# Routed expert layer: second projection as three float16 products, and a new order around it

## The chip, the cores and the metric

The kernel runs on one core of a Trainium2 chip. The metric is the device time of one launch in microseconds. A core has the engines PE (TensorE, matrix products), DVE (VectorE), ACT (ScalarE) and POOL (GpSimd), and SP (SyncE), which here issues the transfers of the stage in question. Each engine works through its own list of instructions in order, and semaphores tie the lists together. A difference of 0.2%, some 12 us, is what a measurement of this kernel can tell from no change.

## The reference

Sixty-four sequences of 128 tokens with 128 features go through four pairs of an attention layer and a feed-forward layer, each behind a layernorm, scaled by tanh of a gate and added to x. The change is in the second feed-forward layer, where each token goes to two of eight experts:

```python
def _L1_ffn_ref(x, Wg, W1, W3, W2):     # 8192 tokens, D = 128, F = 512, E = 8
    xf = x.reshape(-1, Dd)
    logits = xf @ Wg
    top_v, top_i = jax.lax.top_k(logits, TOP_K)          # TOP_K = 2
    top_w = jax.nn.softmax(top_v, axis=-1)
    h1 = jnp.einsum('nd,edf->enf', xf, W1)
    h3 = jnp.einsum('nd,edf->enf', xf, W3)
    y = jnp.einsum('enf,efd->end', jax.nn.silu(h1) * h3, W2)
    ...
    out = jnp.sum(sel * top_w[:, :, None], axis=1)       # sel: y of the two chosen experts
```

## The kernel before

x stays in SBUF for the whole launch (`x_res`). Eight stages run one after another with a barrier between them: l0_xattn, l0_ffn, l1_xattn, l1_ffn, l2_xattn, l2_ffn, l3_xattn, l3_ffn. The change is in `l1_ffn`, which has three parts.

`route_tokens` (tiles named l1r) takes the tokens in 16 groups of 512. For each group DVE normalizes, PE turns and multiplies by Wg, DVE picks two experts for each token and computes a row number for each choice (`slots`), and POOL sends the normalized token to these rows of an array in DRAM (`l1_rows`, in the trace `l_rows`) with eight indirect transfers. `fetch` on ACT copies the turned tokens out of PSUM (`xT`). In the first groups the first weights W1 and W3 of all experts are split too: ACT writes the float16 value of 64 x weight (`round_weights`, L1013), DVE the float16 remainder (`split_weights`, L1036). W2 is loaded once, in float32 (`w2`). At the end DVE writes `table`: for each of 40 tiles of 512 rows its first row and its expert.

`run_experts` (tiles named l1e) goes through these 40 tiles. For tile n:

- SP (`load`): two reads of `table` into registers (L1169, L1170), then three transfers: x_in (the 512 rows), parts (the expert's split W1 and W3), down_w (its W2). Ahead of each is a wait for the user of the same buffer two tiles before: for parts the last up, for down_w down (`s_y`). Then `store` of tile n-3. SP's list is written out in full, in this order: x_in, parts, down_w of tile n, store of n-3, then x_in of n+1.
- PE `turn` (L1201): four float32 transposes of x_in into one PSUM bank.
- ACT `high` and DVE `low`: turned tokens as float16 xhi and remainder xlo.
- PE `up`(t), t = 0 to 3 (L1215): six float16 products of 512 columns, three into a bank of h1, three into a bank of h3. There are two banks of each, so up(t) waits for the silu and the gate of up(t-2).
- ACT `silu_` (L1247) and DVE `gate` (L1273): silu(h1) times h3 gives `gated`, four tiles of 128 x 512 float32.
- PE `down` (L1226): 16 float32 products of 128 columns. In each of four column blocks of y four are added up.
- ACT `fetch` (L1254) copies y to `y_out`, and `store` writes it over the tile's own rows.

`combine` (l1c) then gathers the two rows of each token and adds them to x, weighted by `route`, which also holds the factor that undoes the scale of 64.

The order on each engine is set by a list of steps with lags, one list for each engine. In round r each step is run for tile r minus its lag. On PE, before:

```python
steps = [(lambda it: up(it, 0), 2), (lambda it: up(it, 1), 2), (down, 3), (turn, 1),
         (lambda it: up(it, 2), 2), (lambda it: up(it, 3), 2)]
```

So in the round in which the ups are those of tile n, down is that of n-1 and turn that of n+1.

## Time and profile before

| what | value |
|---|---|
| median of 3 runs | 5848.63 us (5847.92 to 5850.41) |
| profiled execution, its own time | 5845.47 us |
| its span | 5843.6 us |
| granted TensorE clock, mean | 0.923 of full speed |
| PE, DVE, ACT, POOL busy, whole span | 84%, 72%, 47%, 36% |
| routing l1r | about 1673 to 1905 us of the span |
| expert tiles l1e | about 1905 to 2298 us |
| combine l1c | about 2298 to 2460 us |

The span is cut into stages by barriers, so a stage's own rows tell what bounds it. A busy PE is not PE at its peak, because its products are pipelined: their records overlap, and the distance from one start to the next tells how fast they go.

### The profile page before, as it was taken

The page shows a single profiled execution, that of the slowest core. Times are in us where ns is not written, and L with a number is a line of the kernel's source. Part 1 is how long each engine was busy: PE and PEld are TensorE (multiplying, and loading weights), DVE is VectorE, ACT ScalarE, POOL GpSimd, SP SyncE. Part 2 cuts the span into 40 slices and gives each one's busy share as a digit, 9 for nine tenths or more (in the row PEclk, how much of TensorE's full clock was granted, in tenths as well). Part 3 has the DMA queues.
Part 4 walks back from the last instruction along what each step waited for, and adds up shares of the span by engine and source line. Part 5 has one row for each costly group of instructions (what it writes and reads, how often), then busy time and mean ns, then how long its engine had stood idle before and what let it go on. Part 6 is the DMA issues. An engine that isn't in the chain of part 4 may idle for free. (4 is left out here: it accounts for less than half of the span.)

```text
span 5843.6 us, 134152 instructions
## 1 busy us (share of the span) xinstructions
PE 4882.0 (84%) x40251; PEld 3691.1 (63%) x40251; DVE 4188.7 (72%) x10467; ACT 2757.5 (47%) x5756; POOL 2105.6 (36%) x2536
## 2 busy tenths in 40 slices
PE   7888998999942996088879998888888799998898
PEld 5666567888842564066657665777776577776544
DVE  7887775777765332288876767888887699997544
ACT  4554674555520332055555544555554355554344
POOL 3332000011037001643333336777776633333300
PEclk9998998999975998599989998999999899998988
DMA  0000500000011343100000000000000000000000
GB/s 33 2 2 21 230 0 16 5 5 5 5 59 43 131 139 102 48 3 2 2 13 1 0 0 9 0 0 0 0 0 6 7 2 2 2 2 6 1 13 16
DMA packets 113844, 136.89 MB, mean 23 GB/s; under 512 B 45016, under 2 KB 88216, under 8 KB 108956
## 3 DMA queue, kind: packets, MB, share of 16 engines
q1 hardware_dynamic: 105504, 118.30, 6.1%
q0 software_dynamic: 8192, 16.79, 1.0%
q8 instruction: 72, 1.18, 0.1%
q14 instruction: 76, 0.62, 0.0%
HBM read 44.85 MB, written 58.72 MB: 18 GB/s over the span
## 5 line engine op out<-in xcount | busy, mean ns | idle before, releaser
L1881 POOL TENSOR_TENSOR l3a_probs<-l3a_probs,l3a_later 128x512 f32<-128x512 f32 x256 | 320.7, 1283 | 4.9 <-DVE l3a_total L2069 4.9
L1867 POOL TENSOR_TENSOR l3a_keys<-l3a_kT,head 128x2048 f32<-128x2048 f32 x64 | 230.5, 3601 | 232.5 <-ACT l3a_kT L1994 232.5
L1296 POOL DMA_INDIRECT l1c_rows<-l_rows,l1f_slots x128 | 122.2, 955 | 443.8 <-PEq L1288 403.3
L359 POOL TENSOR_TENSOR l0x_keys<-l0x_kT,head 128x1232 f32<-128x1232 f32 x64 | 145.1, 2268 | 354.7 <-ACT l0x_kT L446 354.7
L359 POOL TENSOR_TENSOR l2x_keys<-l2x_kT,head 128x1232 f32<-128x1232 f32 x64 | 145.1, 2267 | 321.1 <-ACT l2x_kT L444 321.1
L1929 PE MATMUL l3a_scores<-l3a_keys,l3a_qT 128*128 128x512 f32 x512 | 256.5, 604 | 4.2 <-POOL l3a_keys L1867 4.2
L166 POOL TENSOR_TENSOR l1x_ve<-l1x_mv,eps 128x1 f32<-128x1 f32 x64 | 12.3, 191 | 656.1 <-DVE l1x_mv L158 656.1
L294 PE MATMUL l3a_po<-l3a_vals,l3a_probsT 128*128 128x32 f32 x2048 | 248.1, 269 | 0.1
L294 PEld LDWEIGHTS l3a_po<-l3a_vals,l3a_probsT 128*128 128x128 f32 x2048 | 247.1, 192 | 0.4 <-ACT l3a_probsT L275 0.4
L250 ACT ACTIVATE l3a_probs<-l3a_probs 128x512 f32<-128x512 f32 x256 | 161.7, 632 | 180.5 <-DVE l3a_probs L241 175.5
L1367 POOL TENSOR_TENSOR l2f_hid<-l2f_prod,l2f_route 128x512 f32<-128x512 f32 x128 | 152.2, 1194 | 255.3 <-DVE l2f_prod L1514 242.2
L273 ACT ACTIVATE l0x_hiT<-l0x_turned 77x512 f16<-77x512 f32 x256 | 147.4, 592 | 158.1 <-PE l0x_po L294 126.9
L273 ACT ACTIVATE l2x_hiT<-l2x_turned 77x512 f16<-77x512 f32 x256 | 147.3, 592 | 151.3 <-PE l2x_po L294 127.6
L1215 PE MATMUL l1e_h<-l1e_xhi,l1f_parts 128*128 128x512 f16 x640 | 205.1, 382 | 9.7 <-DVE l1e_gated L1273 8.2
L273 ACT ACTIVATE l3c_hiT<-l3c_turned 77x512 f16<-77x512 f32 x256 | 150.5, 588 | 106.7 <-PE l3c_po L294 104.2
L280 DVE SCALAR_TENSOR_TENSOR l1x_loT<-l1x_turned,l1x_hiT 77x512 f16<-77x512 f32 x256 | 168.8, 679 | 44.2 <-ACT l1x_hiT L273 44.1
L1867 POOL TENSOR_TENSOR l3c_keys<-l3c_kT,head 128x1232 f32<-128x1232 f32 x64 | 144.0, 2251 | 156.2 <-ACT l3c_kT L1994 156.2
L280 DVE SCALAR_TENSOR_TENSOR l0x_loT<-l0x_turned,l0x_hiT 77x512 f16<-77x512 f32 x256 | 170.1, 683 | 41.5 <-ACT l0x_hiT L273 39.6
L280 DVE SCALAR_TENSOR_TENSOR l2x_loT<-l2x_turned,l2x_hiT 77x512 f16<-77x512 f32 x256 | 170.1, 683 | 38.2 <-ACT l2x_hiT L273 36.4
L808 ACT ACTIVATE l0f_relu<-l0f_h,l0f_route 128x512 f32<-128x512 f32 x256 | 158.0, 687 | 83.5 <-DVE l0f_route L847 44.3
L1273 DVE TENSOR_TENSOR l1e_gated<-l1e_h,l1e_silu 128x512 f32<-128x512 f32 x160 | 110.7, 692 | 115.8 <-ACT l1e_silu L1247 115.8
L1929 PE MATMUL l3c_scores<-l3c_keys,l3c_qT 128*128 128x308 f32 x512 | 191.3, 455 | 1.0 <-POOL l3c_keys L1867 1.0
(520 smaller groups left out, 17315.5 us busy)
## 6 DMA issues: line engine op xcount, KB each, us to landing
l_rows<-l0f_zeros SPq DMA_DIRECT2D x34, 1024.0 KB, 25.9
l1f_parts<-l1f_split SPq DMA_DIRECT2D x40, 512.0 KB, 3.6
l1e_x_in<-l_rows SPq DMA_DIRECT2D x40, 256.0 KB, 2.8
l1f_down<-l1f_w SPq DMA_DIRECT2D x40, 256.0 KB, 2.4
l_rows<-l1e_y_out SPq DMA_DIRECT2D x40, 256.0 KB, 2.7
l1f_w<-in_L_W SPq DMA_DIRECT2D x16, 256.0 KB, 3.2
out_x<-x_res SPq DMA_DIRECT2D x16, 256.0 KB, 2.0
x_res<-in_x SPq DMA_DIRECT2D x1, 3840.0 KB, 12.6
```

The costliest lines, as they stand in the source:

```text
L250: act.activation(v, v, ACT.Exp, scale=self.scale).then_inc(self.s_exp, 1)
L273: act.activation(self.hiT[c % 2][:, :], src, ACT.Copy, scale=SPLIT_EXP).then_inc(self.s_fetch, 1)
L280: dve.scalar_tensor_tensor(self.loT[c % 2][:, :], self.ps_turn[c % 2][0:self.keys, :], SPLIT_EXP, self.hiT[c % 2][:, :], ALU.mult, ALU.sub ...
L294: last = pe.matmul(out_of(h), p[c % 2][:, cols], v, start=(i == 0), stop=(i == len(products) - 1))
L359: pool.tensor_tensor(keys[it.par][:, :, :], kT[it.par][:, :].unsqueeze(1).to_broadcast([P, HEADS, KEYS]), g.head8[:, :].unsqueeze(2).to_br ...
L808: act.activation(relu[e][:, :], ps_h[e][:, :], ACT.Relu, scale=rt.w[it.par][:, j, e:e + 1]).then_inc(s_relu, 1)
L1215: last = pe.matmul(bank[:, :], parts[p][:, w, f], x[p][:, :], start=(k == 0), stop=(k == 2))
L1296: pool.indirect_dma_start(rows[p][:, k * P:(k + 1) * P], None, g.xs[:, :], bass.IndirectOffsetOnAxis(ap=slots[:, it.b * CHOICES + k:it.b * ...
L1367: pool.tensor_tensor(hid[k % 2][:, :].rearrange("p (e m) -> p e m", m=M), prod[k % 2][:, :].rearrange("p (e m) -> p e m", m=M), rt.w[it.pa ...
L1867: pool.tensor_tensor(keys[it.par][:, :, :, :], kT[it.par][:, :, :].unsqueeze(2).to_broadcast([P, J, G4, T]), g.head32[:, :].unsqueeze(1).u ...
L1881: pool.tensor_tensor(v, v, later[:, :].unsqueeze(1).to_broadcast([P, 4, T]), ALU.mult).then_inc(s_masked, 1)
L1929: pe.matmul(scores[c][:, 0:G4 * T], qT[it.par][:, c, :], keys[it.par][:, c, :, :].rearrange("p h t -> p (h t)"), start=True, stop=True).th ...
```

## The change

Down is done in float16, by three products in place of one. With gated = ghi + glo and 64 x W2 = whi + wlo, all four in float16, y is ghi x whi + ghi x wlo + glo x whi. For this:

- `split2` holds both parts of W2 for all experts. ACT writes the first in one instruction of 128 x 4096 in routing, behind the third group's function, DVE the second behind the fourth group's choice. The transfer down_w now reads from `split2`: 2 x 512 float16 in each partition, where it was 512 float32.
- `gate` takes over the factor 1/64^2 of h3, so `route` keeps only 1/64, that of W2.
- ACT gets `round_gated`(t), gated to ghi, DVE gets `gated_rest`(t), the remainder glo, t = 0 to 3.
- `down` waits for the last glo in place of the last gated, and has 48 products in place of 16.
- On PE, turn and up(2) now stand ahead of down.

SP's program keeps its order and its waits.

```diff
@@ route_tokens, ScalarE
+                    if isinstance(it.b, int) and it.b == 2:
+                        act.wait_ge(s_w2, 16)
+                        act.activation(split2[:, :, 0, :], w2[:, :, :], ACT.Copy, scale=SPLIT).then_inc(s_w2hi, 1)
@@ route_tokens, VectorE
+                    if isinstance(it.b, int) and it.b == 3:
+                        dve.wait_ge(s_w2hi, 1)
+                        dve.scalar_tensor_tensor(split2[:, :, 1, :], w2[:, :, :], SPLIT, split2[:, :, 0, :], ALU.mult, ALU.subtract)
...
-                    dve.tensor_scalar(one[:, :], one[:, :], g.gates[:, 5:6], SPLIT ** -2, ALU.mult, ALU.mult)
+                    dve.tensor_scalar(one[:, :], one[:, :], g.gates[:, 5:6], 1.0 / SPLIT, ALU.mult, ALU.mult)
@@ run_experts, SyncE
-                    sp.dma_start(down_w[p][:, :], w2[:, bass.ds(e, 1), :].rearrange("p o f -> p (o f)")).then_inc(s_down_w[p], 16)
+                    sp.dma_start(down_w[p][:, :, :], split2[:, bass.ds(e, 1), :, :].rearrange("p o k f -> p (o k) f")).then_inc(s_down_w[p], 16)
@@ run_experts, TensorE
-                    pe.wait_ge(s_gated, nth(it, FT))
+                    pe.wait_ge(s_glo, nth(it, FT))
                     pe.wait_ge(s_down_w[p], loads(it))
                     if (due := nth(it, ago=2)) is not None:
                         pe.wait_ge(s_fetched, due)
                     for j in range(W // P):
+                        cols = slice(j * P, (j + 1) * P)
                         for t in range(FT):
-                            last = pe.matmul(ps_y[p][:, j * P:(j + 1) * P], gated[p][t][:, j * P:(j + 1) * P],
-                                             down_w[p][:, t * P:(t + 1) * P], start=(t == 0), stop=(t == FT - 1))
+                            for k, (x, w) in enumerate(((ghi, 0), (ghi, 1), (glo, 0))):
+                                last = pe.matmul(ps_y[p][:, cols], x[p][t][:, cols], down_w[p][:, w, t * P:(t + 1) * P],
+                                                 start=(t == 0 and k == 0), stop=(t == FT - 1 and k == 2))
                     last.then_inc(s_y, 1)
 
-                steps = [(lambda it: up(it, 0), 2), (lambda it: up(it, 1), 2), (down, 3), (turn, 1),
-                         (lambda it: up(it, 2), 2), (lambda it: up(it, 3), 2)]
+                steps = [(lambda it: up(it, 0), 2), (lambda it: up(it, 1), 2), (turn, 1), (lambda it: up(it, 2), 2),
+                         (down, 3), (lambda it: up(it, 3), 2)]
@@ run_experts, ScalarE
-                steps = [(lambda it: silu_(it, 0), 2), (lambda it: silu_(it, 1), 2), (high, 1), (fetch, 3),
-                         (lambda it: silu_(it, 2), 2), (lambda it: silu_(it, 3), 2)]
+                def round_gated(it, t):
+                    p = it.par
+                    act.wait_ge(s_gated, nth(it, FT, t))
+                    if t == 0:
+                        if (due := nth(it, ago=2)) is not None:
+                            act.wait_ge(s_y, due)
+                    act.copy(ghi[p][t][:, :], gated[p][t][:, :]).then_inc(s_ghi, 1)
+
+                steps = [(lambda it: silu_(it, 0), 2), (lambda it: round_gated(it, 3), 3), (lambda it: silu_(it, 1), 2),
+                         (lambda it: round_gated(it, 0), 2), (high, 1), (lambda it: silu_(it, 2), 2), (lambda it: round_gated(it, 1), 2),
+                         (fetch, 3), (lambda it: silu_(it, 3), 2), (lambda it: round_gated(it, 2), 2)]
@@ run_experts, VectorE
                 def gate(it, t):
                     p = it.par
                     dve.wait_ge(s_silu, nth(it, FT, t))
+                    dve.scalar_tensor_tensor(gated[p][t][:, :], ps_3[t % 2][:, :], SPLIT ** -2, silu[t % 2][:, :],
+                                             ALU.mult, ALU.mult).then_inc(s_gated, 1)
+
+                def gated_rest(it, t):
+                    p = it.par
+                    dve.wait_ge(s_ghi, nth(it, FT, t))
                     if t == 0:
                         if (due := nth(it, ago=2)) is not None:
                             dve.wait_ge(s_y, due)
-                    dve.tensor_tensor(gated[p][t][:, :], ps_3[t % 2][:, :], silu[t % 2][:, :], ALU.mult).then_inc(s_gated, 1)
-
-                steps = [(lambda it: gate(it, 0), 2), (lambda it: gate(it, 1), 2), (low, 1),
-                         (lambda it: gate(it, 2), 2), (lambda it: gate(it, 3), 2)]
+                    dve.tensor_tensor(glo[p][t][:, :], gated[p][t][:, :], ghi[p][t][:, :], ALU.subtract).then_inc(s_glo, 1)
+
+                steps = [(lambda it: gate(it, 0), 2), (lambda it: gated_rest(it, 3), 3), (lambda it: gate(it, 1), 2),
+                         (lambda it: gated_rest(it, 0), 2), (low, 1), (lambda it: gate(it, 2), 2), (lambda it: gated_rest(it, 1), 2),
+                         (lambda it: gate(it, 3), 2), (lambda it: gated_rest(it, 2), 2)]
```

PE in the middle of the tiles, before: the end of up(1) of tile n, down of n-1 (`l1e_y`), the turn of n+1 (`l1e_xT`), the start of up(2) of n.

```order
L1215 MATMUL l1e_h<-l1e_xlo,l1f_parts 128x512
L1215 MATMUL l1e_h<-l1e_xhi,l1f_parts 128x512
L1226 MATMUL l1e_y<-l1f_down,l1e_gated 128x128 x16
L1201 MATMUL l1e_xT<-ident,l1e_x_in 128x128 x4
L1215 MATMUL l1e_h<-l1e_xhi,l1f_parts 128x512
L1215 MATMUL l1e_h<-l1e_xlo,l1f_parts 128x512
```

The same place now: the end of up(1), the turn, up(2), and the start of down, whose last two rows repeat sixteen times.

```order
L1224 MATMUL l1e_h<-l1e_xhi,l1f_parts 128x512
L1210 MATMUL l1e_xT<-ident,l1e_x_in 128x128 x4
L1224 MATMUL l1e_h<-l1e_xhi,l1f_parts 128x512
L1224 MATMUL l1e_h<-l1e_xlo,l1f_parts 128x512
L1224 MATMUL l1e_h<-l1e_xhi,l1f_parts 128x512 x2
L1224 MATMUL l1e_h<-l1e_xlo,l1f_parts 128x512
L1224 MATMUL l1e_h<-l1e_xhi,l1f_parts 128x512
L1237 MATMUL l1e_y<-l1f_down,l1e_ghi 128x128 x2
L1237 MATMUL l1e_y<-l1f_down,l1e_glo 128x128
```

The turn of tile n+1 and up(2) of n have moved ahead of down of n-1.

SP at the same place, before: the wait for down and the load of down_w, the store, the two reads of the table, and x_in of the next tile.

```order
L1181 ISA [waits l1e_s_y]
L1181 DMA l1f_down<-l1f_w 128x512
L1186 DMA l_rows<-l1e_y_out 128x4x128 [waits l1e_s_fetched]
L1169 TENSOR_LOAD l1f_table
L1169 ISA x2
L1170 TENSOR_LOAD l1f_table
L1170 ISA x2
L1174 ISA [waits l1e_s_turned]
L1174 DMA l1e_x_in<-l_rows 128x4x128
```

SP now:

```order
L1190 ISA [waits l1e_s_y]
L1190 DMA l1f_down<-l1f_split 128x1024
L1195 DMA l_rows<-l1e_y_out 128x4x128 [waits l1e_s_fetched]
L1178 TENSOR_LOAD l1f_table
L1178 ISA x2
L1179 TENSOR_LOAD l1f_table
L1179 ISA x2
L1183 ISA [waits l1e_s_turned]
L1183 DMA l1e_x_in<-l_rows 128x4x128
```

Nothing has moved here; only the source of down_w and its type are new.

## Rows read from the trace of the kernel before

**Rows 1.** Window, length, busy PE, PEld, DVE, ACT, POOL, clock, DMA share, GB/s.

```profile
1925.00:2265.00 340.00, 332.44 (x2130) 222.96 (x2129) 123.16 (x178) 123.61 (x215) 0.00 (x0) 1.00 0.40 136
```

**Rows 2.** Timeline of PE in one tile: start us, length us, line, operation.

```profile
2103.45 3.73 PE L1226 MATMUL l1e_y<-l1f_down,l1e_gated 128*128 128x128 f32 x32
2107.02 0.60 PE L1201 MATMUL l1e_xT<-ident,l1e_x_in 128*128 128x128 f32 x4
2107.46 0.38 PE L1215 MATMUL l1e_h<-l1e_xhi,l1f_parts 128*128 128x512 f16 x1
...
2108.54 0.59 PE L1215 MATMUL l1e_h<-l1e_xhi,l1f_parts 128*128 128x512 f16 x2
...
2110.42 0.38 PE L1215 MATMUL l1e_h<-l1e_xhi,l1f_parts 128*128 128x512 f16 x1 [0.21 <-DVE l1e_gated L1273]
...
2113.01 3.73 PE L1226 MATMUL l1e_y<-l1f_down,l1e_gated 128*128 128x128 f32 x32
```

**Rows 3.** Groups of instructions, expert tiles: busy us, mean ns, idle before them.

```profile
L1273 DVE TENSOR_TENSOR l1e_gated<-l1e_h,l1e_silu 128x512 f32<-128x512 f32 x160 | 110.7, 692 | 115.8 <-ACT l1e_silu L1247 115.8
L1247 ACT ACTIVATE l1e_silu<-l1e_h 128x512 f32<-128x512 f32 x160 | 95.6, 598 | 107.9 <-PE l1e_h L1215 103.4
...
L1265 DVE SCALAR_TENSOR_TENSOR l1e_xlo<-l1e_xT,l1e_xhi 128x512 f16<-128x512 f32 x40 | 27.7, 692 | 145.1 <-ACT l1e_xhi L1241 145.1
```

**Rows 4.** Timeline of SP's queue over the same tiles: issue of transfers.

```profile
2107.31 0.49 SPq L1181 DMA_DIRECT2D l1f_down<-l1f_w  x1
...
2110.55 0.38 SPq L1174 DMA_DIRECT2D l1e_x_in<-l_rows  x1
...
2116.87 0.49 SPq L1181 DMA_DIRECT2D l1f_down<-l1f_w  x1
...
2119.98 0.38 SPq L1174 DMA_DIRECT2D l1e_x_in<-l_rows  x1
```

**Rows 5.** Waits of SP's queue, expert tiles: total us, times, longest us.

```profile
SPq L1181 <- PE l1e_y L1226: 202.0, 38, 5.9
```

**Rows 6.** Timeline of the first two tiles' loads and the first turn.

```profile
1905.11 0.40 SPq L1174 DMA_DIRECT2D l1e_x_in<-l_rows  x1
...
1906.37 0.51 SPq L1181 DMA_DIRECT2D l1f_down<-l1f_w  x1
1907.88 1.12 PE L1201 MATMUL l1e_xT<-ident,l1e_x_in 128*128 128x128 f32 x4 [19.89 <-DMA l1e_x_in<-l_rows]
1908.93 0.41 SPq L1174 DMA_DIRECT2D l1e_x_in<-l_rows  x1
```

**Rows 7.** The page's list of transfers: KB each, median us to landing.

```profile
l1e_x_in<-l_rows SPq DMA_DIRECT2D x40, 256.0 KB, 2.8
```

**Rows 8.** Timeline of PE and its weight loads, twelve float16 products of 65 columns.

```profile
1302.43 0.20 PE L294 MATMUL l1x_po<-l1x_ctx_hi,l1x_hiT 77*128 77x65 f16 x1
1302.43 0.10 PEld L294 LDWEIGHTS l1x_po<-l1x_ctx_lo,l1x_hiT 77*128 77x128 f16 x1
...
1302.77 0.19 PE L294 MATMUL l1x_po<-l1x_ctx_hi,l1x_loT 77*128 77x65 f16 x1
```

**Rows 9.** Groups: a float16 copy out of SBUF on ACT, a weight remainder on DVE.

```profile
L597 ACT ACTIVATE l0f_xhi<-l0f_xT 128x512 f16<-128x512 f32 x16 | 10.1, 630 | 0.5
...
L1036 DVE SCALAR_TENSOR_TENSOR l1f_split<-l1f_w,l1f_split 128x1024 f16<-128x1024 f32 x8 | 9.6, 1226 | 8.3 <-ACT l1f_split L1013 8.3
```

**Rows 10.** Timeline of routing, one group of tokens; idle time before it in brackets.

```profile
1729.91 0.17 DVE L1100 CAST l1f_slots<-l1r_index 128x8 uint32<-128x8 f32 x1
...
1742.04 0.17 DVE L1100 CAST l1f_slots<-l1r_index 128x8 uint32<-128x8 f32 x1
...
1743.20 1.11 DVE L576 TENSOR_SCALAR l1r_xn<-x_res,l1r_mv,l1r_rstd 128x128 f32<-128x128 f32 x4 [0.98 <-DMA l_rows<-l1r_xn,l1f_slots]
...
1745.52 0.59 ACT L1020 COPY l1r_xT<-l1r_xT 128x512 f32<-128x512 f32 x1 [8.79 <-PE l1r_xT L586]
```

**Rows 11.** Busy time by engine in a window of the first layer, columns as in rows 1.

```profile
146.00:292.00 146.00, 129.22 (x1361) 97.07 (x1362) 124.33 (x292) 78.58 (x206) 51.26 (x52) 0.93 0.01 2
```

More of the change, by code:

```diff
@@ L902, in l1_ffn @@
         split = st.sb("split", [P, E, 2, 2 * F], F16)
-        parts, down_w = st.sb2("parts", [P, 2, 2 * F], F16), st.sb2("down", [P, FT * P])
+        split2 = st.sb("split2", [P, E, 2, FT * P], F16)
+        parts, down_w = st.sb2("parts", [P, 2, 2 * F], F16), st.sb2("down", [P, 2, FT * P], F16)
         slots, route = st.sb("slots", [P, n * CHOICES], U32), st.sb("weights", [P, n * CHOICES])
@@ L907, in l1_ffn, with route_tokens @@
         s_whi, s_wlo = st.sem("s_whi"), st.sem("s_wlo")
-        route_tokens(nc, g, a, st, n, E, F, TILES, wg, w13, w2, split, slots, route, table,
+        route_tokens(nc, g, a, st, n, E, F, TILES, wg, w13, w2, split, split2, slots, route, table,
                      s_g, s_w13, s_w2, s_whi, s_wlo)
-        run_experts(nc, g, st, E, F, TILES, w2, split, parts, down_w, table)
+        run_experts(nc, g, st, E, F, TILES, split2, split, parts, down_w, table)
         combine(nc, g, st, n, slots, route)
-def route_tokens(nc, g, a, outer, n, E, F, TILES, wg, w13, w2, split, slots, route, table, s_g, s_w13, s_w2, s_whi, s_wlo):
+def route_tokens(nc, g, a, outer, n, E, F, TILES, wg, w13, w2, split, split2, slots, route, table, s_g, s_w13, s_w2, s_whi, s_wlo):
     tokens = g.B * P
@@ L937, in route_tokens @@
             st.sem(k) for k in ("s_set", "s_chosen", "s_pos", "s_held", "s_slot", "s_count")]
-        s_sent = g.s_sent
+        s_sent, s_w2hi = g.s_sent, st.sem("s_w2hi")
         with nc.Block() as block:
@@ L1140, in _, with run_experts @@
                 dve.drain()
-def run_experts(nc, g, outer, E, F, TILES, w2, split, parts, down_w, table):
+def run_experts(nc, g, outer, E, F, TILES, split2, split, parts, down_w, table):
     FT = F // P
@@ L1154, in run_experts @@
         gated = [[st.sb(f"gated{i}{t}", [P, W]) for t in range(FT)] for i in range(2)]
+        ghi = [[st.sb(f"ghi{i}{t}", [P, W], F16) for t in range(FT)] for i in range(2)]
+        glo = [[st.sb(f"glo{i}{t}", [P, W], F16) for t in range(FT)] for i in range(2)]
         y_out = st.sb2("y_out", [P, W])
@@ L1158, in run_experts @@
         s_x, s_parts, s_down_w, s_out = st.sem2("s_x"), st.sem2("s_parts"), st.sem2("s_down_w"), st.sem2("s_out")
-        s_turned, s_hi, s_lo, s_up, s_silu, s_gated, s_y, s_fetched = [
-            st.sem(k) for k in ("s_turned", "s_hi", "s_lo", "s_up", "s_silu", "s_gated", "s_y", "s_fetched")]
+        s_turned, s_hi, s_lo, s_up, s_silu, s_gated, s_y, s_fetched, s_ghi, s_glo = [
+            st.sem(k) for k in ("s_turned", "s_hi", "s_lo", "s_up", "s_silu", "s_gated", "s_y", "s_fetched", "s_ghi", "s_glo")]
         with nc.Block() as block:
```

## The prediction

> **What bounds the kernel now.** The change touches one of eight layers, and the page's 84% for PE is an average over all of them, so I looked first for this layer's rows. In the expert tiles PE is busy 332.4 of 340 us at a granted clock of 1.00, DVE and ACT about 123 us each [rows 1]: the forty tiles are bound by PE. The timeline of one tile says with what [rows 2]. Down starts at 2103.45 and again at 2113.01, a period of 9.56 us. In it down takes 3.57 (to the turn at 2107.02), the turn 0.44 (to 2107.46), and the four ups 24 x 0.2155 = 5.17 (2107.46 to 2108.54 is five products). That leaves 0.37: up(2) ends at 2108.76, one product after 2108.54, and the up that takes its bank again starts at 2110.42. These 1.66 us are silu and gate, and the up between them fills only 1.29.
>
> The view that decides is another one, SP's queue [rows 4]. Down ends at 2107.02, and 0.29 later, at 2107.31, SP issues down_w, behind it the store, two reads of the table, and only then x_in, at 2110.55: 3.24 behind down_w. A tile later it is 3.11 (2116.87 to 2119.98). It is the reads that take this time and not the store, since on the second tile, with no store between, x_in still comes 2.56 behind down_w (1906.37 to 1908.93) [rows 6]. The x_in issued at 2110.55 belongs to the turn one period after the one at 2107.02, so at 2116.58; with 2.8 us to landing [rows 7] it lies ready some 3 us ahead of it. And SP does stand at down: its longest wait is for l1e_y ahead of down_w, 202.0 us in 38 times [rows 5]. So x_in is chained to the end of a down, and only the distance from that down to the next turn hides it.
>
> **Removed and added on PE.** Down was 16 float32 products, 3.57 us. Now it is 48 float16 products of 128 columns, and no row has this shape. From below, products of 65 columns start 31 ns apart (1302.43 to 1302.77 is eleven steps) [rows 8]. From above, 512 columns are 215.5 ns apart [rows 2]. Between them 447 columns cost 184.5 ns, 2.42 a ns, so 128 columns take 31 + 63 / 2.42 = 57 ns and down 48 x 0.057 = 2.74 us: 0.83 less. The lower end is 128/512 of 215.5, 54 ns (2.59 us), the upper 60 (2.88). If nothing else came late, the period would be 8.73. The 0.37 stays: up(1) is still only one up behind the up(3) whose bank it takes. Up(2) has up(1) and the turn ahead of it, 1.73 us, and needs 1.66.
>
> **Added on ACT and DVE.** ACT gets four roundings a tile, by the nearest row, a float16 copy of that size out of SBUF, 630 ns each [rows 9]. With its six operations of 0.60 [rows 3] that is 6.1 us. DVE gets four subtractions at 0.69 beside its five operations of 0.69 [rows 3]: 6.2 us. Both are under even 8.73, and in the new order each stands behind a silu or a gate, where its engine waits for the next up anyway. The last remainder of tile n-1 stands behind gate(0) of tile n and ends about 3.5 us after up(0) starts, some 3 us before down wants it. So the cost is zero; without that cover it would be up to one operation a tile, 0.6 us or 24 us in all. Gate turns into a product with a constant, 692 ns for the one kind and the other [rows 3].
>
> **Moved: the term that decides.** On PE the turn of tile n+1 now stands ahead of down of n-1, where it stood behind, and up(2) too. SP's program is what it was: x_in of n+2 behind down_w of n+1, which waits for down of n-1. Before, 9.56 us lay between the end of that down and the turn of n+2. Now only up(3), up(0), up(1) and the stall do: 3 x 1.29 + 0.37 = 4.24 us. But x_in needs 0.29 (end of down to down_w) + 3.11 (to x_in) + 2.8 (landing; from the issue at 1905.11 to the first product of the first turn at 1907.88 it is 2.77 [rows 6]) = 6.20 us. So the turn waits 1.96 us, with up(2), down and up(3) queued behind it. This is a closed loop, once a tile: 6.20 + turn 0.44 + up(2) 1.29 + down 2.74 = **10.67 us** against 9.56, so 1.11 more. The quicker down gains its 0.83 and the wait takes 1.96.
>
> It holds from turn(3), the first whose x_in stands behind a wait for down, to turn(39): 37 x 1.11 = 41.1 us. The last two downs lie outside it: -1.7. Ends per tile: 10.42 (54 ns, landing 2.7), and 11.24 (3.24, landing 3.0, 60 ns, and 0.1 for PE to start after a wait).
>
> **Added in routing.** The second weights are split once, 4096 columns in one instruction on each engine. DVE: 1226 ns for 1024 columns [rows 9], 692 for 512 [rows 3], 1.04 a column, so 1226 + 3072 x 1.04 = 4.4 us. Routing goes round in 12.1 us (slots at 1729.91 and 1742.04), and DVE's idle time in it is the 0.98 ahead of xn [rows 10], so 3.5 us come on top; ends 0 and 4.4. ACT: at most 8 x 0.63 = 5.0 us, in the 8.79 in which it idles ahead of its copy of xT [rows 10]: zero, and if it slipped it would be 5 us once. The down_w loads keep their bytes (2 x 512 float16 for 512 float32). Three more semaphores to clear are under 1 us.
>
> **Sum.** 41.1 - 1.7 + 3.5 = 42.9 on the profiled execution of 5845.5 gives 5888.4. The median of the runs is 3.2 above that execution, so 5892. With the ends: 37 x 0.86 - 2 = 30 and 37 x 1.68 - 2 + 4.4 = 65, so 5879 to 5913 for this case.
>
> **Rivals.**
> (1) The input is there in time, and the change gives what PE alone would: 40 x 0.83 = 33 less, 3.5 more, 5819. It takes over as soon as x_in is ready within 4.24 us of down's end, that is with 1.15 in place of 3.11 from down_w to x_in. For it: the reads of the table aren't among the timeline's rows, and I only infer that they fill the gap. Against it: the gap is there with a store (3.24, 3.11) and without (2.56). 10%. Halfway, within 12 us of no change: 3%.
> (2) Weight loads set the pace. Each of the 48 products has a load of its own, shown at 0.10 us [rows 8]. Were that the spacing (98 ns), down would take 4.70 us, more than before, the loop 12.63, and the kernel 5848.6 + 37 x 3.07 + 2 + 3.5 = 5968. Against it: the 65-column products have the same loads and start every 31 ns. The Trainium skill ("TensorE: Matmul & The Clock Gate", section "Back-to-back issue gap") gives about 81 ns for products of 128 columns in a stream of loads and products; by that figure down takes 3.9 us, the loop 11.8, the kernel about 5936. The same sentence has about 131 ns for 512 columns, where this trace shows 215.5 [rows 2], so I go by the rows. 8%.
> (3) The clock falls, since PE now idles 2 of every 10.7 us at one go. In the first layer, where PE is busy 129.2 of 146 us in many short gaps, the granted clock is 0.93 [rows 11]. At that level the 4.47 us of PE work in the loop get 0.34 longer: 12 us more, 5904. 10%. At the lower level of 1.2 GHz throughout, the loop is 4.47 longer, 6057; no row of a stage this busy shows that: 2%.
>
> **How the numbers follow.** Forecast 67%, 5892; clock at 0.93 10%; weight loads 8%; input in time 10%; halfway 3%; low clock 2%. The range 5875 to 5940 holds the forecast with its ends, the 0.93 clock and the lower part of rival 2, about 8 in 10. A measurement of this kernel can tell 0.2%, 12 us, from no change. Faster 0.10, same 0.03, slower 0.87.
>
> **What would show it.** In the profile after: PE's turn (l1e_xT) waits for DMA l1e_x_in some 37 times, about 72 us in total; a tile's period is 10.7 us; down takes 2.7 us at 57 ns a product; x_in is still issued 3.1 behind down_w; routing is 3.5 us longer; ACT and DVE are busy some 60% of a tile. If PE waits for the turn under 10 us in all, rival 1 holds; if down takes over 3.5 us, rival 2; if PE stands ahead of down with l1e_glo as the releaser, the 3 us of cover on DVE were wrong.

## The result, and the profile after

The changed kernel takes 5907.37 us (median of 4 runs, 5904.12 to 5912.34), the kernel before 5849.52 (5847.92 to 5851.04). The ratio is 1.010 with an interval of 1.0082 to 1.0117: slower by 58 us. The profiled execution took 5904.12 us, its span is 5901.9. The forecast was slower, 5892, in a range from 5875 to 5940.

Where the time went shows best by stages, since barriers cut them apart. Between the first load of x_in and the first gather of combine lie 397.4 us before (1905.0 to 2302.4) and 454.7 after (1909.3 to 2364.0): the tiles are 57.3 us longer. Routing, from its first tile to that first x_in, went from 226.0 to 229.9. What is left are differences of a few us either way in the other layers.

The waits of the changed kernel in the expert tiles (waiter, releaser, total us, times, longest us):

```profile
DVE l1e_gated L1290 <- ACT l1e_silu L1258: 153.8, 117, 3.9
...
PE l1e_xT L1210 <- DMA l1e_x_in<-l_rows: 89.5, 38, 20.0
...
PE l1e_h L1224 <- DVE l1e_gated L1290: 8.2, 39, 0.3
...
PE l1e_y L1237 <- DVE l1e_glo L1299: 2.8, 1, 2.8
```

PE's turn waits for its input 38 times, 89.5 us. The first, 20.0 us, is the start of the stage and was there before too [rows 6]. The other 37 are new, 69.5 us, 1.88 each. Down waits for the last remainder once only, at the very last tile, so in all others the roundings and remainders did stay under cover.

One tile on PE and on SP's queue, from one turn to the next:

```profile
2102.29 0.66 PE L1210 MATMUL l1e_xT<-ident,l1e_x_in 128*128 128x128 f32 x4 [1.83 <-DMA l1e_x_in<-l_rows]
2102.78 0.38 PE L1224 MATMUL l1e_h<-l1e_xhi,l1f_parts 128*128 128x512 f16 x1
...
2104.08 0.28 PE L1237 MATMUL l1e_y<-l1f_down,l1e_ghi 128*128 128x128 f16 x2
...
2106.70 0.22 PE L1237 MATMUL l1e_y<-l1f_down,l1e_glo 128*128 128x128 f16 x1
2106.76 0.38 PE L1224 MATMUL l1e_h<-l1e_xhi,l1f_parts 128*128 128x512 f16 x1
...
2107.05 0.49 SPq L1190 DMA_DIRECT2D l1f_down<-l1f_split  x1
...
2107.63 0.54 SPq L1195 DMA_DIRECT2D l_rows<-l1e_y_out  x1
...
2110.12 0.37 SPq L1183 DMA_DIRECT2D l1e_x_in<-l_rows  x1
...
2113.22 0.66 PE L1210 MATMUL l1e_xT<-ident,l1e_x_in 128*128 128x128 f32 x4 [2.04 <-DMA l1e_x_in<-l_rows]
```

The whole loop can be read off. Down ends at 2106.76, down_w is issued 0.29 later, x_in 3.07 behind it at 2110.12, and the turn starts 3.10 after that. Down takes 2.68 us, 55.8 ns a product (47 steps from 2104.08 to 2106.70), where it took 3.57 [rows 2]. Down_w to x_in is as before [rows 4]: in both kernels the median of the 39 pairs is 3.09. What is new is that the 4.2 us from the end of down to the next turn can't cover it.

Not all tiles take 10.7 us. Of the 39 periods (a period is the time from one turn to the next) most lie between 10.5 and 11.1, and eight between 12.0 and 12.7. Three stretches side by side (window, length, busy us of PE, PEld, DVE, ACT, POOL, granted clock, DMA share, GB/s): a usual tile, the slow one after it, and a stretch within that slow one.

```profile
2102.29:2113.22 10.93, 8.68 (x77) 5.35 (x77) 5.97 (x10) 5.59 (x10) 0.00 (x0) 1.00 0.37 127
2113.22:2125.75 12.53, 10.48 (x78) 6.67 (x78) 5.85 (x9) 5.59 (x10) 0.00 (x0) 0.86 0.31 105
2113.80:2117.70 3.90, 3.90 (x27) 2.71 (x26) 1.93 (x3) 1.70 (x3) 0.00 (x0) 0.58 0.00 1
```

In that stretch of 3.9 us the granted clock is 0.58 of full speed on the mean, so PE was at its lower level of 1.2 GHz for most of it; 0.86 over the whole tile makes that some 3.5 us. The stretch begins just behind a wait for x_in. The kernel before has 1.00 over its tiles [rows 1]; the changed one has 0.97:

```profile
1925.00:2320.00 395.00, 322.12 (x2733) 199.38 (x2731) 209.05 (x323) 200.35 (x359) 0.00 (x0) 0.97 0.34 117
```

In routing the remainder of the second weights took 4.42 us on DVE. The next two rows are DVE and POOL at that place; POOL's transfer of rows takes 0.96 otherwise.

```profile
1740.11 4.42 DVE L1077 SCALAR_TENSOR_TENSOR l1f_split<-l1f_w,l1f_split 128x4096 f16<-128x4096 f32 x1
1740.43 4.92 POOL L976 DMA_INDIRECT l_rows<-l1r_xn,l1f_slots  x1 [0.30 <-issue]
```

So POOL's transfer ended only 0.8 us behind DVE's instruction. This comes back in the experiments.

### The profile page after: what moved, and what is told of

Its sections match the earlier page's. It is cut to its first block and busy times, and to the rows that moved or that the text cites. A ratio compares the mean times of both kernels' runs of the same rounds, so it can differ in the third digit from the quotient of the medians.

```text
span 5901.9 us, 135829 instructions
## 1 busy us (share of the span) xinstructions
PE 4864.2 (82%) x40891; PEld 3658.9 (62%) x40891; DVE 4290.0 (73%) x10628; ACT 2843.6 (48%) x5917; POOL 2108.1 (36%) x2536
## 5 line engine op out<-in xcount | busy, mean ns | idle before, releaser
L1290 DVE SCALAR_TENSOR_TENSOR l1e_gated<-l1e_h,l1e_silu 128x512 f32<-128x512 f32 x160 | 110.6, 691 | 156.7 <-ACT l1e_silu L1258 153.8
L280 DVE SCALAR_TENSOR_TENSOR l0x_loT<-l0x_turned,l0x_hiT 77x512 f16<-77x512 f32 x256 | 170.1, 683 | 41.4 <-ACT l0x_hiT L273 39.4
```

Source lines behind the costliest of these rows:

```text
L280: dve.scalar_tensor_tensor(self.loT[c % 2][:, :], self.ps_turn[c % 2][0:self.keys, :], SPLIT_EXP, self.hiT[c % 2][:, :], ALU.mult, ALU.sub ...
```

## The experiments

Each edits the changed kernel, some on top of an earlier experiment, but for experiment 4, which edits the kernel before. They were measured in three batches, each beside its own runs of the kernel before (medians 5852.7, 5852.0 and 5850.0 us), and the ratios are to those. Stage times come from the profiled execution of each. "Tiles" is the time from the first x_in to the first gather, "last layer" is the last feed-forward layer, which no edit touches.

| run | us, median | ratio to before, interval | tiles us | usual period us | last layer us |
|---|---|---|---|---|---|
| before | 5849.5 | | 397.4 | 9.56 | 282.5 |
| changed | 5907.4 | 1.0082 to 1.0117 | 454.7 | 10.7 | 282.6 |
| e1_down_w_later | 5817.8 | 0.9929 to 0.9968 | 363.3 | 8.67 | 290.0 |
| e2_reads_ahead | 5847.7 | 0.9982 to 1.0002 | 388.9 | 9.35 | 288.8 |
| e3_pe_order_of_before | 5864.1 | 1.0012 to 1.0033 | 405.3 | 9.65, 9.82 | 289.7 |
| e4_f32_new_order | 5929.6 | 1.0121 to 1.0155 | 476.6 | 11.6 | 282.6 |
| e5_down_last | 5813.4 | 0.9913 to 0.9943 | 349.1 | 8.31 | 299.9 |
| e6_split_at_end | 5822.3 | 0.9933 to 0.9963 | 363.1 | 8.67 | 289.9 |
| e7_best | 5802.6 | 0.9908 to 0.9935 | 349.3 | 8.31 | 289.1 |
| e8_store_behind | 5827.1 | 0.9941 to 0.9972 | 362.6 | 8.67 | 296.5 |
| e9_changed_split_at_end | 5904.7 | 1.0079 to 1.0122 | 444.7 | 10.7 | 282.6 |
| e10_split_in_tiles | 5801.4 | 0.9905 to 0.9934 | 348.9 | 8.31 | 282.5 |
| e11_filler | 5907.3 | 1.0079 to 1.0110 | 441.9 | 10.7 | 296.5 |

The last column is the reason to read the stages and not only the totals: a layer with the same instructions takes 282.5 to 299.9 us. Its length goes with the granted clock. Here is the layer in the changed kernel, in experiment 11 and in experiment 5, columns as above:

```profile
5611.70:5894.30 282.60, 251.42 (x1038) 134.23 (x1038) 126.47 (x477) 135.84 (x290) 15.68 (x26) 0.86 0.04 14
5604.10:5900.60 296.50, 267.79 (x1038) 145.05 (x1038) 126.81 (x477) 136.40 (x290) 15.71 (x26) 0.80 0.04 14
5504.10:5804.00 299.90, 271.56 (x1038) 146.54 (x1038) 126.74 (x476) 136.43 (x290) 15.67 (x26) 0.79 0.04 13
```

All five kernels with 282.5 or 282.6 us have 0.86 there, the five with 288.8 to 290.0 have 0.82 or 0.83.

### Experiment 1: is it the place of x_in behind the wait for down?

```diff
+                def load_down(it):
                     if (due := nth(it, ago=2)) is not None:
                         sp.wait_ge(s_y, due)
                     sp.dma_start(down_w[p][:, :, :], ...)
...
-                skewed(sp, TILES, [(load, 0), (store, 3)], TILES)
+                skewed(sp, TILES, [(load, 0), (load_down, 1), (store, 3)], TILES)
```

> The changed kernel with one step moved on SP: the load of down_w for tile n is issued behind x_in and parts of tile n+1, so that x_in no longer stands behind a wait for the down of the round before. Nothing else is changed. Theory A (the loop down, down_w, table reads, x_in, turn costs the time): PE's wait for l1e_x_in goes from 89.5 us to about the 20 us of the first tile, the period of a tile is 8.7 us, and the kernel takes 5849.5 - 36 + 4.3 (longer routing) = 5818 us, below the kernel before. Theory B (the wait for the input only covers a slowness of the float16 chain itself, roundings and remainders on ScalarE and VectorE): another wait takes its place on PE, with l1e_glo or l1e_gated as the releaser, the period stays above 10 us and the kernel at 5890 to 5907. Theory C on the clock (the dips to a lower clock come with the float16 products, not with the idle time): the granted clock in the expert tiles stays near 0.96 and some periods are 1.5 us longer than the others, 5830 to 5835; by theory A with idle time as the cause it is 0.99 or more.

Measured: 5817.8 us, forecast 5818. PE's waits:

```profile
PE l1e_xT L1214 <- DMA l1e_x_in<-l_rows: 20.0, 1, 20.0
PE l1e_h L1228 <- DVE l1e_gated L1294: 8.2, 39, 0.2
PE l1e_y L1241 <- DVE l1e_glo L1303: 2.8, 1, 2.8
```

Its window in the tiles, columns as above:

```profile
1925.00:2200.00 275.00, 268.30 (x2421) 172.25 (x2419) 179.43 (x286) 174.06 (x318) 0.00 (x0) 1.00 0.45 150
```

All 37 waits are gone and nothing took their place; the wait for l1e_glo is the one of the last tile again. All periods are 8.66 or 8.67 from the fourth on, and the clock is 1.00 with the same float16 products. So theory A holds and B falls. It also says that the arithmetic of the change is a gain once its input is fetched in time: 397.4 to 363.3 us in the tiles, and the 0.89 us a tile between 9.56 and 8.67 is what down became shorter by (3.57 to 2.68).

### Experiment 2: do the table reads fill the gap?

```diff
+                    if it.b + 1 < TILES:
+                        read(it.b + 1)
                     if (due := nth(it, ago=2)) is not None:
                         sp.wait_ge(s_y, due)
                     sp.dma_start(down_w[p][:, :, :], ...)
```

> The changed kernel with its order of transfers kept, but the two table reads for tile n+1 are done ahead of the wait for down and not behind it. This tests the 2 us for which no row stands between the store and x_in. Theory A (the reads fill that gap): down_w to x_in falls from 3.1 to about 1.15 us, x_in lands 0.29 + 1.15 + 2.8 = 4.2 us after down's end, just as PE is free for the turn, the period is 8.7 to 8.9 us and the kernel takes 5820 to 5830 us. Rival (the gap is the queue's own, for instance the time until it takes another transfer of rows): x_in stays 3.1 us behind down_w and the kernel at 5907.

Measured: 5847.7 us, between the two. The reads do fill the gap, and the rest of the loop is longer than I had it. SP's queue:

```profile
2107.73 0.52 SPq L1196 DMA_DIRECT2D l1f_down<-l1f_split  x1
2108.36 0.53 SPq L1201 DMA_DIRECT2D l_rows<-l1e_y_out  x1
2109.08 0.41 SPq L1187 DMA_DIRECT2D l1e_x_in<-l_rows  x1
```

X_in is issued 1.35 behind down_w (median of 39: 1.33), so the reads are the 1.8 us that are gone. But x_in then lands later. Landing time of x_in, window 1950 to 2200, in this kernel:

```profile
DMA to landing us min/median/max: 3.1/3.2/3.8
```

and in the changed kernel, same window:

```profile
DMA to landing us min/median/max: 2.7/2.8/3.2
```

The loop is then 0.29 + 1.33 + 3.22 (landing) + 0.04 (until PE starts) + 0.49 (turn) + 1.29 + 2.68 = 9.34, and most periods are 9.2 to 9.5. I had left landing at 2.8; with x_in as the third transfer issued within 1.4 us it is 0.4 more.

### Experiment 3: PE in the order of before

```diff
-                steps = [..., (turn, 1), (lambda it: up(it, 2), 2), (down, 3), (lambda it: up(it, 3), 2)]
+                steps = [..., (down, 3), (turn, 1), (lambda it: up(it, 2), 2), (lambda it: up(it, 3), 2)]
```

> The changed kernel with PE's list in the order of before: down ahead of the turn and of up(2). Theory A: the turn no longer waits for its input, but now down of tile n-1 comes straight after up(1) of n and waits for the last remainder l1e_glo, which is ready about 3.6 us after up(0) starts where PE is free at 2.8, and the turn, silu and gate behind it come late too. By the durations in the traces the period is 9.6 to 9.7 us, the kernel 5849.5 + 5 + 4.3 = about 5859 us, with PE waiting for l1e_glo some 25 us in total. Rival (down was moved for nothing, and its cover is wide enough): 8.7 us and 5820.

Measured: 5864.1 us, periods of 9.65 and 9.82 in turn.

```profile
PE l1e_y L1237 <- DVE l1e_glo L1299: 29.2, 40, 3.0
...
PE l1e_xT L1210 <- DMA l1e_x_in<-l_rows: 19.9, 1, 19.9
```

So moving down was not done for nothing: without it down waits for the remainder in every tile (29.2 us in all) and what stands behind it comes late too. Moving it cured that wait and made the longer one for x_in. By time, this order is 43 us better than the changed kernel's and still 0.2% slower than before.

### Experiment 4: only the order, with float32 products

```diff
 (the kernel before; on ACT fetch moves behind silu(2), as in the change)
-                steps = [..., (down, 3), (turn, 1), (lambda it: up(it, 2), 2), (lambda it: up(it, 3), 2)]
+                steps = [..., (turn, 1), (lambda it: up(it, 2), 2), (down, 3), (lambda it: up(it, 3), 2)]
```

> The kernel before (float32 down, no roundings) with only PE's list in the order of the change, and y's copy on ScalarE behind silu(2) as there. Theory A: the loop is 6.2 + 0.44 + 1.29 + 3.57 = 11.5 us, against 9.56 before, so 37 x 1.94 = 72 us more and 5921 us, and the turn waits for l1e_x_in about 100 us in total. Theory B (the float16 chain is what costs): the same time as before, 5850. On the clock, theory A (idle time at the turn makes it fall now and then) expects dips here too, so a granted clock below 0.97 in the expert tiles and up to 15 us more; theory C (it comes with float16 products) expects 0.99 as before.

Measured: 5929.6 us, forecast 5921. The turn waits for x_in as it does in the changed kernel:

```profile
PE l1e_xT L1201 <- DMA l1e_x_in<-l_rows: 86.2, 38, 19.9
```

I had expected about 100 us of waiting here. Most periods lie at 11.4 to 11.8 against 11.5 worked out, and three stand out, at 13.23 or 13.24. In one of them the clock is 0.87:

```profile
2060.50:2073.70 13.20, 11.23 (x60) 7.26 (x60) 3.46 (x5) 3.57 (x6) 0.00 (x0) 0.87 0.29 97
```

So the new order alone costs 80 us, without any float16 product, and slow tiles come with it too. In the tiles of this run the clock is 0.98 to 0.99. Theory C, that float16 products bring the slow tiles, is out: here they come without such products, in experiment 1 the products come without slow tiles.

### Experiment 5: down at the end of the round

```diff
 (experiment 1; on ACT fetch moves to the start of the next round)
-                steps = [..., (turn, 1), (lambda it: up(it, 2), 2), (down, 3), (lambda it: up(it, 3), 2)]
+                steps = [..., (turn, 1), (lambda it: up(it, 2), 2), (lambda it: up(it, 3), 2), (down, 3)]
```

> The first experiment's kernel (down_w one tile later on SP) with down of tile n-1 at the end of PE's round, behind up(3), and y's copy on ScalarE at the start of the next round. In the first experiment every tile still has the stall of 0.37 us: up(1) comes one up behind the up(3) whose bank it takes. Theory: with the turn between up(1) and up(2) and down between up(3) and up(0), each up has another 0.44 or 2.6 us between itself and the user of its bank, so the stall goes: the period is 8.67 - 0.37 = 8.30 us, PE's wait for l1e_gated falls from 8.2 us to about 0, and the kernel takes 5818 - 40 x 0.37 = 5803 us. Rival (the stall moves to another up, or DVE, busy 6 of 8.3 us, is late with gate or remainder): the period stays at 8.6 to 8.7 and the kernel at 5815 to 5820.

Measured: 8.31 us a tile, forecast 8.30, and PE never idle in this window:

```profile
1925.00:2200.00 275.00, 275.00 (x2522) 180.86 (x2521) 183.93 (x299) 182.08 (x332) 0.00 (x0) 1.00 0.47 158
```

The tiles lose 14.2 us against experiment 1 (363.3 to 349.1). The total of 5813.4, forecast 5803, shows only 4.4 of it: in the profiled execution the last layer took 299.9 us where it took 290.0.

### Experiments 6, 7 and 9: where the second weights are split

```diff
-                    if isinstance(it.b, int) and it.b == 3:
-                        dve.wait_ge(s_w2hi, 1)
-                        dve.scalar_tensor_tensor(split2[:, :, 1, :], ...)
...
                 dve.tensor_copy(table[0:1, TILES:2 * TILES], last_e[0:1, :])
+                dve.wait_ge(s_w2hi, 1)
+                dve.scalar_tensor_tensor(split2[:, :, 1, :], ...)
```

> The changed kernel with only the remainder of the second weights on VectorE (one instruction, 4.4 us) moved from the fourth group to behind the last table entry of routing, where POOL still sends rows for 5 us. Theory (in the loop over groups VectorE has no idle time to hide it): the first x_in of the tiles is issued 4.3 us earlier than in the changed kernel, the rest of the profile is the same, 5907 - 4 = 5903 us. Rival (it was hidden already, the later start has another cause): no change, 5907, and the first x_in at the same place.

This kernel was not what its text says: by my mistake it also has the edit of experiment 1. It is to be set against that run, which took 5817.8 us to its 5822.3. Its tiles are the same (363.1 and 363.3). The loop over groups does end 4.9 us earlier within routing, but the first x_in comes no earlier: 228.9 us after routing's first tile, against 230.2. The rows of DVE and POOL at the end of routing say why:

```profile
1891.87 4.43 DVE L1145 SCALAR_TENSOR_TENSOR l1f_split<-l1f_w,l1f_split 128x4096 f16<-128x4096 f32 x1 [0.17 <-issue]
1892.56 4.57 POOL L976 DMA_INDIRECT l_rows<-l1r_xn,l1f_slots  x1 [0.30 <-issue]
1897.43 0.96 POOL L976 DMA_INDIRECT l_rows<-l1r_xn,l1f_slots  x1 [0.30 <-issue]
```

I had meant POOL's last transfers to hide the remainder. They can't, since POOL's transfer does not end before DVE is done, here as in the changed kernel's fourth group.

> The changed kernel as it is, with only the remainder of the second weights on VectorE moved behind the last table entry of routing. (The run labelled e6_split_at_end was meant to be this one, but it also had down_w one tile later on SP, so its time is to be set against the first experiment, not against the changed kernel.) In that run the indirect transfer that POOL issued during the 4.43 us remainder took 4.57 us in place of 0.96. Theory (a long DVE instruction with two inputs in SBUF keeps POOL from issuing its indirect transfers, wherever it stands beside them): again one such transfer of about 4.6 us at the end, the first x_in at most 1 us earlier than in the changed kernel (1909.4), and 5906 us. Rival (the split itself hides there, and the other run's first tile was late for another reason): first x_in at about 1905, 5903 us.

Experiment 9 is the kernel that 6 was to be. One transfer of POOL takes 4.58 us, and the first x_in comes 229.6 us after routing's first tile, against 229.9 in the changed kernel: nothing gained, as the theory of the held transfer has it. (Its median of 5904.7 hides a spread of 5892.7 to 5920.1. The profiled run had three slow tiles in place of eight, at 1.7 us each most of the 10 us by which its tiles are shorter.)

> Three edits to the changed kernel together: down_w one tile later on SP, down at the end of PE's round with y's copy at the start of the next on ScalarE, and the remainder of the second weights at the end of routing. Theory: the parts add up, since they lie in different waits: 5907 - 89 - 15 - 4 = 5799 us, about 0.9% below the kernel before, with 8.3 us a tile and a granted clock of 0.99 or more in the tiles. Rival (the tiles are bound by another engine by then): DVE is busy 6.2 of 8.3 us, and if its order costs, 8.6 us a tile and 5812 us.

Experiment 7, which also has the edits of experiments 1 and 5, measured 5802.6 us, forecast 5799, ratio 0.9922: the edits to the tiles add up as worked out (349.3 us), the one to routing brings 0.8 us and not 4.

### Experiment 8: what makes x_in land later

```diff
 (experiment 2, and the store behind x_in)
-                skewed(sp, TILES, [(load, 0), (store, 3)], TILES)
+                skewed(sp, TILES, [(load, 0), (store, 4), (load_rest, 0)], TILES)
```

`load` now issues x_in alone; `load_rest` has parts, the reads for the next tile, the wait for down and down_w.

> The second experiment's kernel (table reads ahead of the wait for down) with the store of a tile moved from ahead of x_in to behind it, so that only down_w stands between the end of down and x_in. In the second experiment x_in was issued 1.33 us behind down_w in place of 3.09, but took 3.2 us to land in place of 2.8, and the period was 9.35 us, not 8.7. Theory (x_in then shares the DMA engines with down_w and the store, and the store's traffic is what slows it): x_in issued 0.6 behind down_w, landing still about 3.1 us after its issue because of down_w, so 0.29 + 0.6 + 3.1 = 4.0 us, under the 4.24 for which PE is busy, a period of 8.7 us and 5825 us. Rival (landing gets longer the closer x_in comes to down_w): landing 3.6 to 4.0 us, a period of 9.0 to 9.3 us, 5835 to 5847 us.

Measured: 5827.1 us, periods of 8.67 in nearly all tiles. SP's queue and, from the list of x_in's transfers, the landing time:

```profile
2110.31 0.51 SPq L1200 DMA_DIRECT2D l1f_down<-l1f_split  x1
2111.02 0.43 SPq L1187 DMA_DIRECT2D l1e_x_in<-l_rows  x1
2111.55 0.50 SPq L1205 DMA_DIRECT2D l_rows<-l1e_y_out  x1
```

```profile
DMA to landing us min/median/max: 2.8/3.0/3.2
```

X_in comes 0.7 behind down_w and takes 3.0 us: 0.29 + 0.7 + 3.0 = 4.0, under the 4.24 that PE has. So of the 0.4 us in landing 0.2 went with the store ahead of x_in, although down_w is now nearer (0.7 us and not 1.33). This is a third way out of the loop: keep the chain but make it short enough.

### Experiment 10: the remainder where POOL is idle

```diff
 (experiment 5; the remainder leaves routing)
             @block.vector
             def _(dve):
+                dve.scalar_tensor_tensor(split2[:, :, 1, :], w2[:, :, :], SPLIT, split2[:, :, 0, :], ALU.mult, ALU.subtract).then_inc(s_w2lo, 1)
...
                 def load_down(it):
+                    if it.b == 0:
+                        sp.wait_ge(s_w2lo, 1)
```

> The best kernel so far (down_w one tile later on SP, down at the end of PE's round) with the remainder of the second weights as VectorE's first instruction in the expert tiles, where POOL has nothing to do and VectorE waits about 6 us for the first tile; the first down_w waits for it. Theory (the same instruction costs nothing where POOL is idle): no indirect transfer over 1.3 us in routing, the first x_in about 4 us earlier than in the kernel with the remainder in the fourth group (1906.9), so near 1903, the tiles unchanged at 8.31 us, and about 5800 us (by the profile's stages 4 us under the fifth experiment). Rival (the first tile then comes late by the 4.4 us, because its low part waits behind it): the first up later by as much, and no gain over the run e7_best.

Measured: 5801.4 us (5798.9 to 5809.5), ratio 0.992. DVE and SP at the start of the tiles:

```profile
1905.23 4.42 DVE L1287 SCALAR_TENSOR_TENSOR l1f_split<-l1f_w,l1f_split 128x4096 f16<-128x4096 f32 x1 [10.24 <-PEq L126]
1906.71 0.40 SPq L1182 DMA_DIRECT2D l1e_x_in<-l_rows  x1
...
1909.57 1.11 PE L1215 MATMUL l1e_xT<-ident,l1e_x_in 128*128 128x128 f32 x4 [20.07 <-DMA l1e_x_in<-l_rows]
```

The remainder ends at 1909.65, before DVE has anything else to do. Routing's first tile to the first x_in is 225.7 us, as before the change (226.0), and 4.5 less than in experiments 1 and 5. I had put the first x_in near 1903 by the times of another run; this run's routing began 4.3 us later, so the difference within the run is the number to take. The tiles take 348.9 us. By its median this is the fastest kernel of the study, 0.8% under the kernel before, though the 1.2 us to experiment 7 are within what the runs can tell.

### Experiment 11: filling the wait with work

```diff
                 def turn(it):
                     p = it.par
+                    if not isinstance(it.b, int) or it.b >= 3:
+                        for k in range(8):
+                            pe.matmul(ps_fill[:, :], parts[1 - p][:, 0, 0:P], xhi[1 - p][:, :], start=(k == 0), stop=(k == 7))
                     pe.wait_ge(s_x[p], loads(it))
```

> The changed kernel with eight float16 products of 512 columns added on PE ahead of each turn from the fourth on, 1.72 us of work into a PSUM bank that nothing reads, in the place where PE waits 2 us for x_in. Added work that changes no result. Theory (the tiles of 12.0 to 12.6 us come from the granted clock, which falls because of the idle time at the turn): PE no longer stands still there, all periods are 10.65 to 10.95 us, the granted clock in the tiles is 0.99 or more, and the kernel takes 5907 - 14 = 5893 us although it does more. Rival 1 (the dips have another cause): they stay and the time is 5907. Rival 2 (the added work doesn't fit into the wait): the period rises, 5910 or more.

The turn of one tile:

```profile
2108.14 1.89 PE L1208 MATMUL l1e_fill<-l1e_xhi,l1f_parts 128*128 128x512 f16 x8
2110.30 0.66 PE L1213 MATMUL l1e_xT<-ident,l1e_x_in 128*128 128x128 f32 x4 [0.26 <-DMA l1e_x_in<-l_rows]
```

Its window in the tiles, columns as above:

```profile
1950.00:2340.00 390.00, 374.79 (x3051) 221.53 (x3048) 211.37 (x326) 202.88 (x363) 0.00 (x0) 1.00 0.36 120
```

In the tiles the theory holds. The periods stay at 10.4 to 11.3 but for one of 11.8 near the start, none is at 12, the clock is 1.00, and the tiles take 441.9 us, 12.8 less than in the changed kernel, with eight products more in each. So the clock fell there because PE stood still at the turn.

The total did not follow: 5907.3 us, where I had 5893. In its profiled execution the last layer takes 296.5 us, 13.9 more than in the changed kernel, at a clock of 0.80 in place of 0.86. That layer's code is the same in both. Why the clock differs there is not shown. One thing goes with it: from the instruction at which the table's last column starts, the clock next rises to full level after 4.7 to 4.8 us in the five kernels with the short layer, and after 4.1 to 4.4 or 5.0 to 5.4 us in the eight others. So the moment at which the layer starts may decide, and not the edit; no run tests it.

## Why the prediction was right, and by how much it was short

**What bounds the tiles, and the loop.** As forecast. The closed loop was put at 10.67 us and most tiles take 10.7. Its parts: 0.29 to down_w as in the sum; 3.11 to x_in, measured 3.09; 2.8 to landing, measured 2.84, with 0.05 until PE starts; the turn 0.44, behind a wait measured 0.49; down 2.74, measured 2.68. With up(2) that makes 10.73, and the usual period is 10.72. The wait of the turn was put at 72.5 us in 37 times, measured 69.5 in 37. Experiment 1 shows that the loop is the cause, experiment 4 that the new order alone is enough for it, and experiment 2 that the reads of the table make 1.8 of the 3.1 us. That the reads fill the gap was inferred ahead of the result, and it holds.

**Down.** 57 ns a product, measured 55.8, 2.68 us in place of 2.74. Rival 2, loads that set the pace, is out: the loads are shown at 102 ns and overlap. The figure of the Trainium skill ("TensorE: Matmul & The Clock Gate", section "Back-to-back issue gap"), some 81 ns for 128 columns, is not what this trace shows. The formula that the same section has for an isolated product at full clock, columns / 2.4 + 2.5 ns, gives an estimate of 55.8, and with that the trace agrees.

**ACT and DVE.** Put at zero, and so it is in 39 of 40 tiles. The last down is the exception, because no ups of a next tile stand ahead of it. It waits 2.79 us for its last remainder, where in the kernel before it waited 1.4 us for `gated`: some 1.4 us once that the sum left out. The row of the last down, then the wait of before:

```profile
2353.97 0.39 PE L1237 MATMUL l1e_y<-l1f_down,l1e_ghi 128*128 128x128 f16 x2 [2.79 <-DVE l1e_glo L1299]
```

```profile
PE l1e_y L1226 <- DVE l1e_gated L1273: 1.4, 1, 1.4
```

The three groups in question (busy us, mean ns, idle before):

```profile
L1299 DVE TENSOR_TENSOR l1e_glo<-l1e_gated,l1e_ghi 128x512 f16<-128x512 f32 x160 | 108.9, 681 | 0.1
L1237 PEld LDWEIGHTS l1e_y<-l1f_down,l1e_ghi 128*128 128x128 f16 x1280 | 105.8, 102 | 14.8 <-issue 4.1 <-DVE l1e_glo L1299 3.3
L1273 ACT CAST l1e_ghi<-l1e_gated 128x512 f16<-128x512 f32 x160 | 97.5, 610 | 0.3 <-DVE l1e_gated L1290 0.3
```

681 and 610 ns stand against 690 and 630 in the sum. In the usual tile DVE is busy 55% and ACT 51% of the time, forecast some 60%. Experiment 3 shows that the cover depends on the new place of down.

**Routing.** 3.5 us forecast, 3.9 measured (226.0 to 229.9). The size was right and the mechanism incomplete. I had DVE's idle time of 0.98 us as all that could hide the instruction. In fact POOL's transfer is held as well, and so the place at the end of routing, which by DVE's list alone is free, is not free.

**The clock: the term that was mis-sized.** The forecast took it as 1.00 and left a fall to rival 3, at 0.93 in all tiles, 12 us, with 10%. Measured is another shape, eight tiles out of 39 with some 3.5 us at the lower level each. The tiles are 57.3 - 39.4 = 17.9 us longer than forecast. The eight slow periods make 13.8 us of that against 10.67 each, the 29 others of the 37 make 2.5, and what lies outside these rounds 1.6. In that last part are the wait of the last down and its clock: it ran at the lower level for the most part (its products start over 3.93 us, against 2.62). So the step that failed is the forecast's assumption that 2 us of idle time in every 10.7 leave the clock alone. It should have stood in the sum with the two levels as ends, and not as a rival. Experiments 1, 4 and 11 tie it to the idle time. Why it falls in these tiles and not in the others with the same wait is not shown.

**The sum.** 5892 against 5907: 43 us forecast, 58 measured; in the tiles 17.9 us were missing and in routing 0.4, and the other layers together were some 3 us shorter in the profiled execution.

## What to carry to other kernels

When a step is moved ahead of another on one engine, look at what the queue behind it is chained to: a load that waits for the step that now comes later has less time until its own user starts. Here it had 9.56 us before and 4.24 after, with 6.2 needed. No row of PE before showed a wait for it; only SP's own wait for down did [rows 5]. And of a wait that is found: first see whether the chain can be led past it (here one transfer a tile later on SP, 90 us), before the work in front of it is made quicker.

## What the runs showed of the hardware that I had not expected

- A DVE instruction with both inputs in SBUF held POOL's indirect transfer until it was done: 0.96 us became 4.92 (the changed kernel), 4.57 and 4.58 (experiments 6 and 9) beside an instruction of 4.4 us, at two places of routing. No run here separates its two inputs from its length. With POOL idle the same instruction costs nothing (experiment 10). The Trainium skill ("SBUF — State Buffer", section "Who interferes with whom") says that DVE and GpSimd share a pair of ports, and that a DVE instruction with two inputs in SBUF contends with a GpSimd instruction that reads SBUF. The traces agree, with these numbers.
- A wait of 1.8 to 2 us on PE in every round of 10.7 us is enough to bring the clock down now and then: eight times in 39 rounds in one execution, three in another of nearly the same kernel, and three in experiment 4, whose down is in float32. Each costs some 1.7 us. Waits of some 0.5 us a round (experiment 2) brought none. Filled with eight products that nobody needs, the wait no longer does it.
- The landing time of a 256 KB load grew from 2.8 to 3.2 us when two others were issued within 1.4 us ahead of it, and was 3.0 with one.
- The last layer, the same code in all kernels, took from 282.5 to 299.9 us. Its length goes with its granted clock, 0.86 down to 0.79. Differences of 10 us in the total of this kernel are therefore to be read by stages.
